# A recurrent kernel's loop body: ten chunks of eight steps instead of one

## The chip, the cores and the metric

The kernel runs on one core of one Trainium2 chip. Its time is the device time in microseconds (us) of one execution. Three executions before the change took 6550.01, 6552.28 and 6560.67 us; the median is 6552.28.

## What is computed

The input `x` has 4 sequences of 512 steps with 512 features, `cond` 4 vectors of 512. Four layers follow each other, each added to its input:

```
x = x + oscillator(cond, cond, x)       # 512 steps, RK4, tanh(q) @ coupling.T in each stage
x = x + gru(cond, x)                    # 512 steps, GRU cell
x = x + attention(x, cond)              # 16 heads, norm with scale and shift from cond
x = x + transformer_block(x, cond)      # attention and MLP
```

The first two are recurrences. One oscillator step has four dependent stages; in each, `dq = q - q**3/3 - p + drive + tanh(q) @ coupling.T + bias`, and the next stage starts from `q + h*dq`. A GRU step is

```
gi = x_t @ W_ih + b_ih ;  gh = h @ W_hh + b_hh
r, z = sigmoid(i_r + h_r), sigmoid(i_z + h_z)
n = tanh(i_n + r*h_n) ;   h = (1 - z)*n + z*h
```

## The kernel before

State vectors are held transposed: 128 partitions, 16 columns (4 groups of features by 4 sequences). Weights are split into two float16 parts, so a product is a few small matmuls of a 128 x 128 weight block with 4 to 32 columns. Each of these loads its own weights first.

The two recurrences run together. The 512 steps are cut into 64 chunks of CH = 8. While the oscillator is at step t, the GRU is at step t - 16, two chunks behind, and the products of the GRU's inputs (`x_t @ W_ih`) are made for a whole chunk at a time, one eighth in each step. So chunk 0 has the oscillator alone, chunk 1 also the input products, chunks 2 to 63 have all three, and two tail chunks finish the GRU.

Each engine has a program of its own for a step, and semaphores order them. In stage s of a step:

- ACT writes tanh(q) in float16 in two halves (L266), then tanh(q) in float32 (L270) and q squared (L274).
- DVE makes the low part of tanh (L414), the cube (L420), and puts the rest of the derivative beside the product (L428).
- TensorE multiplies the coupling's low part (`pe_low`, L165, 16 matmuls) and high part (`pe_high`, L187, 16 matmuls), and fills in GRU products (L198, 96 per step) and input products (L210, 18 per step).
- DVE adds up (L436, two halves), which gives the next stage's q. After the fourth stage it clips (L472).
- POOL keeps the linear part of the derivative (L290, L293) and updates the output rows (L317, L348).

Once per step DVE makes the next step's drive (L441); it is its first instruction of a step and waits for none of the other engines. Once per chunk, in its first step, ACT copies the 12 blocks of input gates out of PSUM (L246).

All four engines call the same generator `chunks` (L480), which lays out the 8 steps of a chunk and repeats them. Chunks 0 and 1 are written out in the program, chunks 2 to 63 are one loop with a register counter, so each engine jumps back at the end of a chunk, 61 times; the two tail chunks are written out again. A step of this loop holds 242 matmuls and as many weight loads on TensorE. The later layers stand behind this phase and are not touched.

Of the kernel before, what the change touches and what calls it, by code (L numbers as in the profile page):

```python
# [12 lines left out]
CH = 8  # L13
LAG = 2 * CH
NCH = T // CH
G3 = 3 * K
WSCALE = 256.0
DT, EPS_P, ALPHA, BETA, CLAMP = 0.01, 0.08, 0.7, 0.8, 20.0
# [53 lines left out]
def recurrence(nc, ctx, sems, phase_block, XT, q0, coupling, bias0, w_ih, w_hh, b_ih, b_hh, hn_bias, x, later):  # L72

    def sb(name, shape, dt=F32):
        return ctx.enter_context(nc.sbuf_tensor(name, shape, dt))
# [12 lines left out]
    biasq = sb("biasq", [P, S])  # L88
    gib, bhh = sb("gib", [P, G3]), sb("bhh", [P, G3])

# [63 lines left out]

    gru_list = [(m, k, w) for w in (1, 0) for m in range(G3) for k in range(K)]
    gi_list = [(m, w, x, k) for m in range(G3) for w, x in ((0, 0), (0, 1), (1, 0)) for k in range(K)]
    GRU_AFTER = (32, 36, 28, 0)
# [212 lines left out]
    def gru_gates(z, j, xs):  # L370

        c = sets[z]
        gi = lambda a, b: GI[:, ds(j, 1), a * S:b * S].rearrange("p o c -> p (o c)")
        pg = PG[:, 0:G3 * 8].rearrange("p (m c) -> p m c", c=8)
        v3 = lambda x: x.rearrange("p (m b) -> p m b", b=B)
# [104 lines left out]
    def chunks(eng, step):  # L480
        def chunk(c, osc, gi, gru):
            for i in range(CH):
                step(i % 2, c, i, osc, gru, c if gru and i == 0 else None, gi)
        chunk(0, True, False, False)
        chunk(1, True, True, False)
        yield
        with eng.Fori(2, NCH) as c:
            chunk(c, True, True, True)
        chunk(NCH, False, True, True)
        chunk(NCH + 1, False, False, True)  # L490
        yield
# [16 lines left out]
    @block.tensor  # L508
    def _(pe):
        pe.wait_ge(wdone, 3)  # L510
        pe.wait_ge(w_free, 3)
        for _ in chunks(pe, lambda z, c, j, o, g, x, gi: pe_step(z, c, j, o, g, gi)):
            pass

    @block.scalar
    def _(act):

        nc.scalar.wait_ge(init, 1)
        nc.scalar.activation(warm[:, 1:2], warm[:, 0:1], ACT.Sigmoid)
        for _ in chunks(act, lambda z, c, j, o, g, x, gi: act_step(z, c * CH + j, o, g, x)):  # L520
            pass
        gru_candidate(0)

    @block.gpsimd
    def _(pool):
        pool.wait_ge(sets[1]["p_ready"], 1)
        pool_start_linear(1, 6)
        for _ in chunks(pool, lambda z, c, j, o, g, x, gi: pool_step(z, c * CH + j, o, g)):
            pass
# [1158 lines left out]
```

## Time and profile before

| | us |
|---|---|
| median of three runs | 6552.28 |
| the profiled execution | 6592.32 |
| its span | 6590.5 |
| oscillator and GRU loop, first step of chunk 2 to last step of chunk 63 | 158.2 to 3997.0 |
| TensorE busy, share of the span | 86% |
| VectorE (DVE) busy | 59% |
| ScalarE (ACT) busy | 39% |
| GpSimd (POOL) busy | 35% |

The profile is one execution; times in it are us from the start of the span. PE is TensorE's matmuls, PEld its weight loads, which overlap the matmuls. An idle time has a releaser: the instruction of another engine that ended it, or "issue", where the profile shows nothing the engine waited for. Matmul ends are modelled, so a gap between weight loads is a surer sign of a stall than a matmul's length.

### The profile page before, as it was taken

To read this page: it belongs to the slowest core of one execution; us is meant where nothing else is said; L and a number is where in the kernel's file an instruction comes from. 1 tells how busy PE (TensorE), PEld (TensorE's weight loads), DVE (VectorE), ACT (ScalarE), POOL (GpSimd) and SP (SyncE) were. 2 spreads that over 40 slices of the span, in tenths; PEclk is the share of its full clock that TensorE was granted. 3 is DMA by queue.
4 is the path that set the end of the run, shared out by engine and by line. 5 is a ranking of instruction groups with operands and counts; after the bars stand their busy time and mean duration, and the time that the engine had idled before them with its cause. 6 is when DMAs were issued, how large, how long until landed. Compare 5 with 4: busy or idle time off the path is not lost. (4 is left out here: it accounts for less than half of the span.)

```text
span 6590.5 us, 323755 instructions
## 1 busy us (share of the span) xinstructions
PE 5654.1 (86%) x135392; PEld 4441.8 (67%) x135392; DVE 3883.8 (59%) x18227; ACT 2550.0 (39%) x12703; POOL 2323.5 (35%) x7530
## 2 busy tenths in 40 slices
PE   4988988988988889889889887667776999999599
PEld 4888888888888888888888886222223555555244
DVE  5655656666656556556656554555653777777633
ACT  2434434444444344344434442333431555555311
POOL 3444444444444444444444442000001333333300
PEclk9999999999999999999999999788886999999799
DMA  2000000000000000000000000000001444443200
GB/s 111 5 4 5 4 4 4 5 4 5 4 5 4 4 5 4 4 4 4 5 4 4 5 4 3 20 20 12 11 17 58 81 84 80 84 84 66 69 13 13
DMA packets 329598, 153.03 MB, mean 23 GB/s; under 512 B 281136, under 2 KB 318000, under 8 KB 327216
## 3 DMA queue, kind: packets, MB, share of 16 engines
q1 hardware_dynamic: 328368, 133.41, 9.0%
q8 instruction: 1165, 19.09, 1.2%
q14 instruction: 65, 0.53, 0.0%
HBM read 49.46 MB, written 4.19 MB: 8 GB/s over the span
## 5 line engine op out<-in xcount | busy, mean ns | idle before, releaser
L165 PE MATMUL osc<-tanh_parts,coupling_lo 128*128 128x4 f16 x32768 | 1194.7, 166 | 401.5 <-issue 278.2
L165 PEld LDWEIGHTS osc<-tanh_parts,coupling_lo 128*128 128x128 f16 x32768 | 1048.1, 104 | 452.2 <-issue 359.8
L266 ACT ACTIVATE tanh_parts<-q 128x8 f16<-128x8 f32 x3072 | 527.5, 207 | 1897.6 <-DVE q L436 1897.3
L187 PE MATMUL osc<-tanh_parts,coupling_hi 128*128 128x8 f16 x32768 | 1194.6, 168 | 54.4 <-issue 27.8
L187 PEld LDWEIGHTS osc<-tanh_parts,coupling_hi 128*128 128x128 f16 x32768 | 1044.6, 104 | 95.2 <-DVE tanh_parts L414 45.0
L436 DVE TENSOR_REDUCE q<-osc 128x8 f32<-128x24 f32 x3072 | 483.6, 182 | 829.1 <-PE osc L187 812.3
L198 PE MATMUL gates<-h_parts,w_hh_lo 128*128 128x8 f16 x24576 | 807.5, 168 | 36.6 <-DVE h_parts L367 35.5
L198 PE MATMUL gates<-h_parts,w_hh_hi 128*128 128x8 f16 x24576 | 807.9, 168 | 10.7 <-issue 9.0
L198 PEld LDWEIGHTS gates<-h_parts,w_hh_lo 128*128 128x128 f16 x24576 | 734.6, 104 | 38.9 <-DVE h_parts L367 37.0
L198 PEld LDWEIGHTS gates<-h_parts,w_hh_hi 128*128 128x128 f16 x24576 | 739.3, 104 | 15.0 <-issue 14.8
L290 POOL TENSOR_TENSOR linear_part<-q,coef 128x64 f32<-128x64 f32 (+2 forms) x1536 | 445.7, 290 | 852.2 <-DVE q L436 554.4
L414 DVE TENSOR_TENSOR tanh_parts<-tanh,tanh_parts 128x16 f16<-128x16 f32 x2048 | 457.6, 223 | 447.0 <-ACT tanh L270 393.6
L293 POOL TENSOR_TENSOR linear<-linear,linear_part 128x64 f32<-128x64 f32 (+2 forms) x1536 | 444.3, 289 | 120.2
L428 DVE TENSOR_TENSOR osc<-linear,cube 128x16 f32<-128x16 f32 x2048 | 449.1, 219 | 36.9 <-POOL linear L304 0.3
L420 DVE SCALAR_TENSOR_TENSOR cube<-sq,q 128x16 f32<-128x16 f32 x2048 | 431.8, 211 | 0.0
L274 ACT ACTIVATE sq<-q 128x16 f32<-128x16 f32 x2048 | 408.4, 199 | 0.0
L329 POOL TENSOR_SCALAR p_state<-p_new 128x16 f32<-128x16 f32 x512 | 102.2, 200 | 801.4 <-DVE p_new L460 801.4
L270 ACT ACTIVATE tanh<-q 128x16 f32<-128x16 f32 x1536 | 306.7, 200 | 0.0
L210 PE MATMUL gi<-x_lo,w_ih_hi 128*128 (+1 forms) x3072 | 275.7, 188 | 15.2 <-issue 7.7
L282 ACT ACTIVATE rz<-s 128x32 f32<-128x32 f32 x512 | 117.4, 229 | 431.4 <-DVE s L383 431.4
L266 ACT ACTIVATE tanh_parts<-q_raw 128x8 f16<-128x8 f32 x1024 | 204.4, 201 | 138.1 <-DVE q_raw L563 61.1
L1508 DVE TENSOR_REDUCE l_negmax<-l_pa 128x1 f32<-128x512 f32 x256 | 173.8, 691 | 140.2 <-PE l_pa L1360 139.8
(243 smaller groups left out, 10319.4 us busy)
## 6 DMA issues: line engine op xcount, KB each, us to landing
l_w_head<-in_qkv_w SPq DMA_DIRECT2D x48, 256.0 KB, 3.5
l_stage<-in_w SPq DMA_DIRECT2D x8, 1024.0 KB, 5.3
l_q_stack<-l_more_prob SPq DMA_DIRECT2D x192, 32.0 KB, 1.8
l_k_stack<-l_more_prob SPq DMA_DIRECT2D x192, 32.0 KB, 1.9
l_ada_w<-in_ada_w SPq DMA_DIRECT2D x1, 6144.0 KB, 17.3
x_time_major<-in_x SPq DMA_DIRECT2D x1, 4096.0 KB, 12.4
l_w_head<-in_out_w SPq DMA_DIRECT2D x16, 256.0 KB, 4.6
l_probT<-l_prob_parts SPq DMA_TRANSPOSE x256, 3.1
```

The costliest lines, as they stand in the source:

```text
L165: nc.tensor.matmul(OUT[h][:, 0, col:col + B], C[1][:, k, m * P:(m + 1) * P], TX[s % 2][:, k, 0:B], start=start, stop=False, skip_group_che ...
L187: r = nc.tensor.matmul(OUT[h][:, :, col:col + B], C[0][:, k, m * P:(m + 1) * P], TX[s % 2][:, k, :].rearrange("p (t b) -> p t b", t=2), st ...
L198: r = nc.tensor.matmul(PG[:, m * 8:m * 8 + 8], WH[w][:, k, m * P:(m + 1) * P], HX[:, k, :], start=(n == 0), stop=(n == len(gru_list) - 1), ...
L266: nc.scalar.activation(TX[s % 2][:, a:b, 0:B], kcols(q, a, b).rearrange("p (k b) -> p k b", b=B), ACT.Tanh, scale=1 / held).then_inc(c["hi ...
L270: nc.scalar.activation(T32[:, :], q[:, :], ACT.Tanh, scale=1 / held).then_inc(c["t32_ready"], 1)
L274: nc.scalar.activation(SQ[:, :], Q[s][z][:, :], ACT.Square, scale=(WSCALE / 3 / held ** 3) ** 0.5).then_inc(c["sq_ready"], 1)
L290: nc.gpsimd.tensor_tensor(PART[:, first:5, :], wide(q[:, :]), COEF[n][:, first:5, :], ALU.mult).then_inc(sets[z]["lin"], 1)
L293: nc.gpsimd.tensor_tensor(LIN[z][:, first:5, :], LIN[z][:, first:5, :], PART[:, first:5, :], ALU.add).then_inc(sets[z]["lin"], 1)
L414: nc.vector.tensor_tensor(TX[s % 2][:, :, B:2 * B], T32[:, :].rearrange("p (k b) -> p k b", b=B), TX[s % 2][:, :, 0:B], ALU.subtract).then ...
L420: stt(CUBE[:, :], SQ[:, :], rate, Q[s][z][:, :], ALU.subtract, ALU.mult).then_inc(c["cube_done"], 1)
L428: nc.vector.tensor_tensor(PRE, LIN[z][:, s, :].rearrange("p (h x) -> p h x", h=2), halves(CUBE), ALU.subtract).then_inc(c["pre_ready"], 1)
L436: nc.vector.tensor_reduce(kcols(out, *half[i]), TERMS[i], AX.X, ALU.add).then_inc(c["q_ready"], 1)
```

## The change

The chunks of the loop are regrouped. Chunks 2 and 3 are written out, as chunks 0 and 1 already are, and the loop over the other 60 chunks has six passes with ten chunks written out in its body. The chunk number, which sets addresses and the value of some waits, becomes `n * 10 + (4 + c)` with the loop's counter n.

```
+PEEL, BODY = 4, 10
...
         chunk(0, True, False, False)
         chunk(1, True, True, False)
         yield
-        with eng.Fori(2, NCH) as c:
+        for c in range(2, PEEL):
             chunk(c, True, True, True)
+        with eng.Fori(0, (NCH - PEEL) // BODY) as n:
+            for c in range(BODY):
+                chunk(n * BODY + (PEEL + c), True, True, True)
         chunk(NCH, False, True, True)
         chunk(NCH + 1, False, False, True)
         yield
```

TensorE's program at the end of the loop body before: the last stage of step 7, the last input products, the loop's counter and the jump back; behind them the first tail chunk's GRU products.

```order
L165 MATMUL osc<-tanh_parts,coupling_lo 128x4 x16
L187 MATMUL osc<-tanh_parts,coupling_hi 128x2x4 x16
L210 MATMUL gi<-x_lo,w_ih_hi 128x32 x2
L210 MATMUL gi<-x_hi,w_ih_lo 128x32 x4
L210 MATMUL gi<-x_hi,w_ih_hi 128x32 x4
L210 MATMUL gi<-x_lo,w_ih_hi 128x32 x4
L210 MATMUL gi<-x_hi,w_ih_lo 128x32 x4
L487 REGISTER_ALU
L487 COMPARE_AND_BRANCH
L198 MATMUL gates<-h_parts,w_hh_lo 128x8 x48
```

The same place now, between the first and the second chunk of the new body (lines stand one lower in the new file):

```order
L211 MATMUL gi<-x_lo,w_ih_hi 128x32 x2
L211 MATMUL gi<-x_hi,w_ih_lo 128x32 x4
L211 MATMUL gi<-x_hi,w_ih_hi 128x32 x4
L211 MATMUL gi<-x_lo,w_ih_hi 128x32 x4
L211 MATMUL gi<-x_hi,w_ih_lo 128x32 x4
L166 MATMUL osc<-tanh_parts,coupling_lo 128x4 x16
L188 MATMUL osc<-tanh_parts,coupling_hi 128x2x4 x16
L199 MATMUL gates<-h_parts,w_hh_lo 128x8 x32
```

Counter and jump are gone from here; the next chunk's first stage stands directly behind. They come once, at the end of the tenth chunk.

DVE's program at the end of a chunk before, with the last sum, the clipping and the jump back:

```order
L436 TENSOR_REDUCE q_raw<-osc 128x8
L390 TENSOR_TENSOR m<-m,gi 128x16
L436 TENSOR_REDUCE q_raw<-osc 128x8
L472 TENSOR_SCALAR q_0<-q_raw 128x16
L487 REGISTER_ALU
L487 COMPARE_AND_BRANCH
```

And now, within the body (`ISA` is the register work for the drive's address):

```order
L437 TENSOR_REDUCE q_raw<-osc 128x8
L391 TENSOR_TENSOR m<-m,gi 128x16
L437 TENSOR_REDUCE q_raw<-osc 128x8
L473 TENSOR_SCALAR q_0<-q_raw 128x16
L442 ISA
L442 SCALAR_TENSOR_TENSOR drive<-x_time_major,biasq 128x16
L360 TENSOR_TENSOR on<-one_minus_z,nn 128x16
```

Here too the next step's first instruction follows directly. Every chunk's instructions are otherwise the same in kind, number and order.

## Rows read from the trace of the kernel before

**Rows 1.** The page: the span and the busy times.
```profile
span 6590.5 us, 323755 instructions
...
PE 5654.1 (86%) x135392; PEld 4441.8 (67%) x135392; DVE 3883.8 (59%) x18227; ACT 2550.0 (39%) x12703; POOL 2323.5 (35%) x7530
```
**Rows 2.** Timeline of DVE, L441, first pass and jump: start, us, instruction, [idle, releaser].
```profile
158.22 0.22 DVE L441 SCALAR_TENSOR_TENSOR drive<-x_time_major,biasq 128x16 f32<-128x16 f32 x1 [0.27 <-issue]
165.20 0.17 DVE L441 SCALAR_TENSOR_TENSOR drive<-x_time_major,biasq 128x16 f32<-128x16 f32 x1
...
207.64 0.17 DVE L441 SCALAR_TENSOR_TENSOR drive<-x_time_major,biasq 128x16 f32<-128x16 f32 x1
215.18 0.18 DVE L441 SCALAR_TENSOR_TENSOR drive<-x_time_major,biasq 128x16 f32<-128x16 f32 x1 [0.43 <-issue]
225.69 0.17 DVE L441 SCALAR_TENSOR_TENSOR drive<-x_time_major,biasq 128x16 f32<-128x16 f32 x1
```
**Rows 3.** Timeline of DVE, L441: chunk 12, and the last step of chunk 63.
```profile
775.85 0.18 DVE L441 SCALAR_TENSOR_TENSOR drive<-x_time_major,biasq 128x16 f32<-128x16 f32 x1 [0.35 <-issue]
786.77 0.18 DVE L441 SCALAR_TENSOR_TENSOR drive<-x_time_major,biasq 128x16 f32<-128x16 f32 x1
794.93 0.18 DVE L441 SCALAR_TENSOR_TENSOR drive<-x_time_major,biasq 128x16 f32<-128x16 f32 x1
...
823.43 0.18 DVE L441 SCALAR_TENSOR_TENSOR drive<-x_time_major,biasq 128x16 f32<-128x16 f32 x1
830.82 0.17 DVE L441 SCALAR_TENSOR_TENSOR drive<-x_time_major,biasq 128x16 f32<-128x16 f32 x1
838.29 0.18 DVE L441 SCALAR_TENSOR_TENSOR drive<-x_time_major,biasq 128x16 f32<-128x16 f32 x1 [0.35 <-issue]
...
3997.01 0.17 DVE L441 SCALAR_TENSOR_TENSOR drive<-x_time_major,biasq 128x16 f32<-128x16 f32 x1
```
**Rows 4.** Timeline of TensorE's weight loads around the first jump back.
```profile
214.21 0.18 PEld L210 LDWEIGHTS gi<-x_hi,w_ih_lo 128*128 128x128 f16 x4
218.00 0.51 PEld L165 LDWEIGHTS osc<-tanh_parts,coupling_lo 128*128 128x128 f16 x16 [3.61 <-issue]
...
220.89 0.13 PEld L165 LDWEIGHTS osc<-tanh_parts,coupling_lo 128*128 128x128 f16 x2 [0.72 <-issue]
```
**Rows 5.** Timeline of ACT and DVE around the same jump.
```profile
214.48 0.21 ACT L266 ACTIVATE tanh_parts<-q_raw 128x8 f16<-128x8 f32 x1 [0.20 <-DVE q_raw L436]
214.58 0.17 DVE L472 TENSOR_SCALAR q<-q_raw 128x16 f32<-128x16 f32 x1
...
215.36 0.30 DVE L414 TENSOR_TENSOR tanh_parts<-tanh,tanh_parts 128x16 f16<-128x16 f32 x1
...
218.92 0.33 DVE L436 TENSOR_REDUCE q<-osc 128x8 f32<-128x24 f32 x2 [2.79 <-PE osc L187]
```
**Rows 6.** Waits of TensorE, 214.5 to 3997: us in total, times, longest.
```profile
PE osc L165 <- issue: 278.2, 185, 3.8
PE osc L187 <- issue: 27.8, 97, 0.6
PE gates L198 <- issue: 9.0, 37, 0.4
PE gi L210 <- issue: 7.7, 24, 0.4
```
**Rows 7.** DMA queues, first 158 to 218, then 218 to 3946: packets, MB, share.
```profile
q8 instruction: 16, 0.26, 1.9%
q14 instruction: 5, 0.04, 0.2%
...
q8 instruction: 1020, 16.71, 1.9%
```
**Rows 8.** Busy time of each engine in chunk 12's stretch, then clock, DMA.
```profile
775.85:838.29 62.44, 55.86 (x1936) 54.05 (x1936) 37.30 (x248) 24.98 (x173) 28.89 (x113) 1.00 0.02 4
```
**Rows 9.** Line 246: count, shortest, median, longest in ns, first and last start.
```profile
L246 ACT ACTIVATE gi<-gi,gib x768: 264/278/363, 158.4 to 4048.3; 128x32 f32<-128x32 f32 x192
```

## What the change is predicted to do

> **What bounds the kernel now.** I read four views, in this order. First the page: TensorE is busy for 86% of a 6590.5 us span [rows 1], but that is an average over three stages. The change touches only the recurrence, whose steps can be told apart by one DVE instruction that runs exactly once in each of the 512 steps (L441, which makes the drive of the next step). So the second view is the start times of L441.
>
> The first pass of the loop is chunk 2, and it is entered by falling in from the code above. Its steps start at 158.22, 165.20 and so on to 207.64 and 215.18 [rows 2]: from the second to the last of its eight steps (207.64 - 165.20) / 6 = 7.07 us each. The next step, the first one after the loop has jumped back, lasts 225.69 - 215.18 = 10.51 us. A pass in the middle of the loop shows the same: 775.85 to 838.29 is 62.44 us, where eight steps of 7.07 would be 56.58 [rows 3]. Over all of it: from 215.18 to the start of the last step at 3997.01 lie 487 steps, of which 61 follow a jump back. 3781.83 - 487 x 7.073 = 337 us are beyond the undisturbed pace, **5.53 us per jump back**.
>
> The third view, TensorE's weight loads around the jump, says who is late. The last load of the pass begins at 214.21, the next at 218.00, with 3.61 us idle that the profile puts on "issue", that is, on nothing it can name; 0.72 us of the same kind come at 220.89, in the middle of a block of 16 loads [rows 4]. ACT has delivered the first tanh half at 214.48 + 0.21 and DVE the low parts by 215.66, and DVE's reduction then waits for TensorE's product for 2.79 us [rows 5]. So neither data nor a semaphore is missing.
>
> The fourth view is the waits of TensorE in the loop after the first pass: 278.2 + 27.8 + 9.0 + 7.7 = 322.7 us of "issue" [rows 6]; for the first pass (158.2 to 214.5) the same view holds no row at all. And the DMA queues say what the engine waits for: in 218 to 3946, 60 passes, the queue of kind "instruction" moved 1020 packets and 16.71 MB, 17 packets of 16 KB per pass [rows 7]. TensorE reads its own program again in every pass. The other queue of that kind, q14, moved 5 packets of 8 KB during the first pass and has no row afterwards: the programs of DVE, ACT and POOL stay where they are once the loop runs.
>
> A page of the Trainium skill describes this: "Runtime: NRT & Kernel Launch", section "Instruction fetch mechanics", says that the instruction memory prefetches in sequence, and that a taken branch to a target outside the pages it holds stalls until the target's page has been fetched. The trace agrees: 3.61 us at the jump, none in the pass that was fallen into.
>
> **The change, part by part.** The same 64 chunks and two tail chunks run in the same order, with the same instructions and waits per step. Chunks 2 and 3 are written out, and 60 chunks go in six passes of ten. Jumps back fall from 61 to 5.
>
> *56 jumps back removed.* The ceiling of what one gives is the 5.53 us above. But not all of it belongs to the jump. About 3.5 is the stall at the jump itself; the remaining 2.0 are smaller stalls in the following steps. Those of the first two steps of a pass (775.85 to 786.77 is 10.92 us, and to 794.93 another 8.16) belong to the restart. Yet the later steps are still not clean: from 794.93 to 830.82 [rows 3], five steps, 7.178 us each, 0.105 over the pace. In a straight run of eighty steps I expect that 0.105 to stay, since it shows no sign of fading: the last of those five steps, 823.43 to 830.82, is 7.39 us. So a chunk without a jump costs 56.58 + 8 x 0.105 = 57.4 us, and a removed jump gives 5.53 - 0.84 = 4.69 us: 56 x 4.69 = **263 us**.
>
> The bounds of this term: with no stall left in straight code, as in the first pass, 56 x 5.53 = 310 us. With every step as slow as that 7.39 us one (0.317 over), 5.53 - 8 x 0.317 = 2.99, 56 x 2.99 = 167 us. I take the 0.105 because it comes from five consecutive steps of a pass whose length (62.44) is near the mean (8 x 7.073 + 5.53 = 62.1).
>
> The same section of the skill says that crossing from one block of instructions to the next is mostly hidden in straight code. By that rule the sum would be the 310 us. The first pass agrees with it; the 0.72 us at 220.89 and the slow later steps do not.
>
> *Five jumps that become dearer.* With ten chunks in the body, DVE, ACT and POOL no longer keep their loops: they too must fetch the target. Today their jump costs little (0.43 us of issue on DVE, [rows 2]). How long their fetch takes no row shows; the nearest is TensorE's 3.61. If they fetch side by side with it, DVE, whose last instruction of the pass ends at 214.75, resumes at 218.36 rather than 215.18, and its low parts of tanh, 0.48 us later by the distance of L441's start to L414's end, come at 218.84. TensorE asks for them after its first 16 loads, 218.00 + 0.51 = 218.51: 0.3 us late. Five times that is under 2 us. If instead the fetches came one after the other, 5 x 3.61 = 18 us; below nothing it can't be, since the five jumps' TensorE stalls are already counted as they are. I take 2.
>
> *What they stream in between.* Three more engines read code throughout. In the first pass they did just that (the 5 packets of q14) and TensorE had no issue wait. Nothing is charged for it.
>
> *Register work.* The chunk number is now a register times ten plus a constant instead of a register. TensorE has 9 register instructions per chunk either way, the loop's own now once in ten chunks; on the others the count is the same to one. So nothing.
>
> *Clock.* The pass shown ran at a granted clock of 1.00, which is the 2.4 GHz level, with its stalls in [rows 8]; there is nothing to gain there.
>
> The sum is 263 - 2 = 261 us. The profiled execution took 6592.3 us, so it would come to 6331. The median of the unprofiled runs is 40 us lower, 6552.3; taking the same 261 off gives **6291 us**. Should all 40 us be the profiler's lengthening of the 61 stalls (0.66 each), the unprofiled gain would be 261 - 56 x 0.66 = 224, 6328 us; that is inside the range.
>
> **Rivals.**
>
> *Straight code is free.* All 56 x 5.53 less 2 comes back: 6552.3 - 308 = 6244 us. For it: seven steps of the first pass at 7.07, no wait. Against: that pass followed sixteen steps without GRU work, in which TensorE asked for instructions more slowly; later passes run with small stalls to their end.
>
> *Fetch at the limit.* TensorE uses up a 16 KB packet every 62.1 / 17 = 3.7 us or less, and the restart shows a fetch taking about as long. With three more readers on the way, most fetches come late and every step is like the 7.39 us one: gain 167 - 18 = 149, 6403 us. For it: TensorE waited at L187, L198 and L210 too, 158 times [rows 6], which are places within a step. Against: those 158 waits are only 44.5 us over 61 passes.
>
> *The other engines lose their loops, and the time is longer than before.* DVE, ACT and POOL execute 586 instructions per chunk. At no more than 16.71 MB / 60 / 3872 = 72 bytes each (TensorE's count per pass, two per weight load, 1936 loads in [rows 8]) that is 42 KB, about five packets of 8 KB per chunk. DVE is in the chain of every stage. If each packet stops the chain for TensorE's 3.6 us, a chunk pays 18 us and gains 4.69: 60 x 13.3 is about 800 us more, 7350 us. It decides from 0.9 us per packet on; below that the kernel is faster. Against: the first pass, in which q14 fetched and no step exceeded 7.07 us. The three together use one packet in 11 us, much longer than a fetch.
>
> *The time is not the jump's.* The first step of each chunk has work that the others do not: 12 copies of the input gates on ACT, 768 in 64 chunks [rows 9]. If this is what makes the step 10.5 us long, it comes in every chunk of the new body as well and the time stays at 6552 us. Against: the first pass has the same work (its first copy is at 158.4) and its first step is 6.98 us.
>
> **How the numbers follow.** 6291 us gets 0.55, 6244 us 0.18, 6403 us 0.18, no change 0.04, slower 0.05. The range goes from just below the full gain, 6240, to near the limit case, 6390. A change below 0.2%, 13 us, cannot be told from none. So faster is 0.91, same 0.04 and slower 0.05.
>
> **What the new profile would show.** Start times of L441 (a line or so lower in the new file) should be 7.07 to 7.2 us apart, with a step of 10 to 11 us only five times, 575 us or so apart. TensorE's issue waits should fall from 323 us to some 70. The instruction queue of TensorE should move about as many packets as now, and q14 have packets all through the loop. A wait called "issue" on DVE, ACT or POOL at the five jumps, of about 3 us, would show the second term. Steps of 7.4 us throughout would mean the limit case, waits of DVE within steps the slower one, and a long first step in every chunk would refute the whole.

## The result and the profile after

The change takes 6330.45 us (6329.23 to 6337.93, 4 runs) against 6551.81 us before on the same footing: a ratio of 0.9662, 95% interval [0.9645, 0.9679], 221 us less. The forecast was 6291 us with a range from 6240 to 6390: the direction and the mechanism came out, the size was 39 us off, and where those 39 us are is the subject of the first experiment.

The page of the changed kernel, span, busy times and the two instruction queues, to be read against [rows 1]:

```profile
span 6327.6 us, 323051 instructions
...
PE 5647.4 (89%) x135392; PEld 4441.5 (70%) x135392; DVE 3882.0 (61%) x18227; ACT 2549.9 (40%) x12703; POOL 2327.5 (37%) x7530
...
q8 instruction: 1065, 17.45, 1.2%
q14 instruction: 424, 3.47, 0.2%
```

Each engine executes as many instructions that count as busy as before, and the busy times hardly move; what has left is idle time. Now the timeline of DVE with the line that opens each step, L442 in the new file, to be read against [rows 2, 3]: the first step of chunk 2; the last step of a pass and the three steps behind it; the last step of chunk 63.

```profile
157.66 0.18 DVE L442 SCALAR_TENSOR_TENSOR drive<-x_time_major,biasq 128x16 f32<-128x16 f32 x1
...
839.21 0.17 DVE L442 SCALAR_TENSOR_TENSOR drive<-x_time_major,biasq 128x16 f32<-128x16 f32 x1
850.33 0.17 DVE L442 SCALAR_TENSOR_TENSOR drive<-x_time_major,biasq 128x16 f32<-128x16 f32 x1 [3.88 <-issue]
860.28 0.17 DVE L442 SCALAR_TENSOR_TENSOR drive<-x_time_major,biasq 128x16 f32<-128x16 f32 x1
868.00 0.17 DVE L442 SCALAR_TENSOR_TENSOR drive<-x_time_major,biasq 128x16 f32<-128x16 f32 x1
...
3736.78 0.17 DVE L442 SCALAR_TENSOR_TENSOR drive<-x_time_major,biasq 128x16 f32<-128x16 f32 x1
```

The 495 steps take 3579.12 us where they took 3838.78, 259.7 us less. At the pace of 7.073 us they would take 3501.1, so 78.0 us are still lost. A jump back shows as three long steps, the last one of a pass and the two behind it: 868.00 - 839.21 = 28.79, 7.6 us over three steps at the pace. By the same view the five jumps lose 7.6, 5.4, 7.7, 6.9 and 7.7 us, 35.3 together or 7.05 each. The 61 jumps of the kernel before lose 4.96 each by this view. The other 42.7 us are spread over 480 steps, 0.089 each.

The timeline around that jump, which answers to [rows 4, 5]:

```profile
849.88 0.21 ACT L267 ACTIVATE tanh_parts<-q_raw 128x8 f16<-128x8 f32 x1 [3.90 <-issue]
850.03 0.32 POOL L291 TENSOR_TENSOR linear_part<-q,coef 128x64 f32<-128x64 f32 x1 [4.00 <-issue]
...
850.73 0.51 PEld L166 LDWEIGHTS osc<-tanh_parts,coupling_lo 128*128 128x128 f16 x16 [4.63 <-ACT tanh_parts L267]
...
854.09 0.58 PEld L199 LDWEIGHTS gates<-h_parts,w_hh_lo 128*128 128x128 f16 x19 [2.08 <-issue]
```

All four engines now stand on issue together, 3.9 to 4.0 us on ACT, POOL and DVE. TensorE's own stall is no longer what is seen: it resumes when ACT's tanh arrives, 4.63 us after its last load. A second stall on issue of 2.08 us follows, where before it was 0.72 [rows 4].

TensorE's waits in the loop, against the 322.7 us of [rows 6]:

```profile
PE osc L166 <- ACT tanh_parts L267: 24.7, 26, 4.8
PE gates L199 <- issue: 21.1, 48, 2.0
PE osc L166 <- issue: 9.9, 21, 4.5
PE gi L211 <- issue: 4.3, 14, 0.4
PE osc L188 <- issue: 4.0, 19, 0.4
```

39.3 us of issue are left, and 24.7 us are waits for ACT, mostly at the five jumps.

### The profile page after: what moved, and what is told of

Same layout as the page of the kernel before. It is cut to its first block and busy times, and to the rows that moved or that the text cites. A ratio compares the mean times of both kernels' runs of the same rounds, so it can differ in the third digit from the quotient of the medians.

```text
span 6327.6 us, 323051 instructions
## 1 busy us (share of the span) xinstructions
PE 5647.4 (89%) x135392; PEld 4441.5 (70%) x135392; DVE 3882.0 (61%) x18227; ACT 2549.9 (40%) x12703; POOL 2327.5 (37%) x7530
## 5 line engine op out<-in xcount | busy, mean ns | idle before, releaser
L188 PE MATMUL osc<-tanh_parts,coupling_hi 128*128 128x8 f16 x32768 | 1178.8, 168 | 35.8 <-issue 4.0
L199 PE MATMUL gates<-h_parts,w_hh_lo 128*128 128x8 f16 x24576 | 810.8, 168 | 45.0 <-DVE h_parts L368 35.3
```

The costliest lines, as they stand in the source:

```text
L188: r = nc.tensor.matmul(OUT[h][:, :, col:col + B], C[0][:, k, m * P:(m + 1) * P], TX[s % 2][:, k, :].rearrange("p (t b) -> p t b", t=2), st ...
L199: r = nc.tensor.matmul(PG[:, m * 8:m * 8 + 8], WH[w][:, k, m * P:(m + 1) * P], HX[:, k, :], start=(n == 0), stop=(n == len(gru_list) - 1), ...
```

## The experiments

The kernel before took 6552 us at first and 6568, 6585 and 6564 us in the three later sessions, so each version is compared by its ratio to the runs of before in its own session.

**e1. The kernel before, profiled again** (no edit).

> The kernel before, unchanged, profiled once more. The profiled execution the prediction read took 6592.3 us, 40 us over the median of the runs. Theory A (the 40 us lie in the stalls after the 61 jumps back, 0.66 us each): the loop, from the first step of chunk 2 to the last of chunk 63, is about 40 us shorter than the 3838.8 us of the first profile, so about 3800, and a jump back costs about 4.9 us instead of 5.5; the stages behind the loop keep 2593 us. Rival B (the 40 us lie in the later layers): the loop is 3839 us again and what is behind it is 40 us shorter, about 2553 us.

This execution took 6560.04 us. Its first and last L441 in the loop, and TensorE's waits:

```profile
157.95 0.22 DVE L441 SCALAR_TENSOR_TENSOR drive<-x_time_major,biasq 128x16 f32<-128x16 f32 x1 [0.27 <-issue]
...
3969.90 0.17 DVE L441 SCALAR_TENSOR_TENSOR drive<-x_time_major,biasq 128x16 f32<-128x16 f32 x1
```

```profile
PE osc L165 <- issue: 268.7, 152, 3.8
PE osc L187 <- issue: 26.9, 79, 0.6
PE gi L210 <- issue: 4.7, 16, 0.4
PE gates L198 <- issue: 3.7, 15, 0.4
```

The loop takes 3811.95 us, 26.8 less than in the profile that the prediction read; what follows it 2588.3 against 2593.4. So of the 32 us between the two executions 27 lie in the loop, as theory A said. A jump costs 5.09 us here instead of 5.53. But it is hardly the jump's own stall that is shorter (the longest is 3.8 us in both): there are 262 waits instead of 343 [rows 6]. The start times of L441 over all passes say where: the three steps around a jump lose 4.84 us instead of 4.96, and each of the five steps behind them, the third to seventh of a pass, loses 0.051 us over the pace instead of 0.115. That is 19 of the 27 us. And this profiled execution lies 8 us under the median of its session, 6568, so being profiled does not lengthen an execution by itself.

**e2. Ten chunks on TensorE alone.**

```
+        body = BODY if eng is nc.tensor else 1
-        with eng.Fori(0, (NCH - PEEL) // BODY) as n:
-            for c in range(BODY):
-                chunk(n * BODY + (PEEL + c), True, True, True)
+        with eng.Fori(0, (NCH - PEEL) // body) as n:
+            for c in range(body):
+                chunk(n * body + (PEEL + c), True, True, True)
```

> Only TensorE gets the body of ten chunks; ACT, DVE and POOL loop over one chunk. Theory A (the gain is TensorE's own refetch after the jump, and the other three, which lose their resident loops in the change, only cost): all of the gain, and the five jumps a little cheaper, since the others stay resident: 6310 to 6328 us against 6330 of the change. Rival B (part of the gain comes from the other engines' jumps): slower than the change, 6350 or more.

6505.76 us, ratio 0.9907 [0.9891, 0.9924]: only 63 us gained, against theory A as it stood. The waits of DVE and of TensorE, and the queue q14 from 300 to 3700:

```profile
DVE drive L442 <- issue: 194.5, 60, 3.8
```

```profile
PE osc L188 <- DVE tanh_parts L415: 172.3, 56, 3.4
```

```profile
q14 instruction: 281, 2.30, 0.2%
```

TensorE's stalls are left at its five jumps only, but it waits for DVE, and DVE stands on issue after each of its own jumps. ACT and POOL have no wait on issue here. DVE's body is one chunk as before, where it paid 0.43 us a jump [rows 2] and q14 was silent [rows 7]; now q14 fetches throughout. What differs for DVE is that two more chunks stand ahead of the loop and that the chunk number is now the counter plus four (e8 does without the second). So a loop body may or may not stay loaded by where it lies, and the theory became: each engine whose body doesn't stay pays at its jump, side by side with the others, and the last one to resume sets the price.

**e3. Ten chunks on ACT, DVE and POOL, one on TensorE.**

```
+        body = 1 if eng is nc.tensor else BODY
```

> Only ACT, DVE and POOL get the body of ten chunks; TensorE jumps back after each chunk as before. Theory A: no gain, 6550 to 6570 us, the five jumps of the others costing at most some us each beside TensorE's 61. Rival B (each engine's jump takes its share): the complement of e2, 6340 to 6500 us. Rival C (three engines that stream their code take TensorE's fetches their time): over 6580 us.

6577.08 us, ratio 1.0008 [0.9999, 1.0018]. Waits of TensorE, then of DVE:

```profile
PE osc L166 <- issue: 176.1, 73, 3.6
PE gates L199 <- issue: 123.4, 126, 2.3
```

```profile
DVE drive L442 <- issue: 16.6, 6, 3.5
```

No gain, as expected, though the time lies 7 us above the expected range: with TensorE's 59 jumps in place, its stalls are there. Two jumps fewer alone should have given 10 us, so some 10 to 20 us (an estimate from the ratio's interval) are left for the five jumps of the three others, for the code that they now read throughout, and for the new place of TensorE's loop. Rival C's time over 6580 us is not reached, but so small a cost is not excluded.

**e4. No loop on any engine.**

```
-        with eng.Fori(0, (NCH - PEEL) // BODY) as n:
-            for c in range(BODY):
-                chunk(n * BODY + (PEEL + c), True, True, True)
+        for c in range(PEEL, NCH):
+            chunk(c, True, True, True)
```

> All 60 chunks written out on all engines, no jump at all. Theory A: the five jumps that are left cost about 7 us each in the profile of the change (first step after the jump about 11.2 us, second 8 to 10, where 7.07 is the pace), so 5 x 7 = 35 us less than the change: about 6295 us, with no step over 8.1 us. Rival D (long straight code lets TensorE's prefetch fall behind more and more, each step nearing 7.4 us): no gain over the change, 6330 us or more.

6277.55 us, ratio 0.9554 [0.9538, 0.957]. TensorE's waits on issue:

```profile
PE gates L199 <- issue: 6.0, 20, 0.5
PE osc L166 <- issue: 4.9, 19, 0.5
PE osc L188 <- issue: 4.7, 17, 0.5
PE gi L211 <- issue: 3.5, 11, 0.5
```

Better than the 6295 expected. Straight code does not fall behind over 3500 us: rival D falls. In all, the 495 steps are 31 us over the pace, 0.063 each, and no wait of TensorE exceeds 0.5 us.

**e5. Ten chunks on TensorE alone, the other loops where they were.**

```
+        if eng is nc.tensor:
+            for c in range(2, PEEL):
+                chunk(c, True, True, True)
+            with eng.Fori(0, (NCH - PEEL) // BODY) as n:
+                for c in range(BODY):
+                    chunk(n * BODY + (PEEL + c), True, True, True)
+        else:
+            with eng.Fori(2, NCH) as c:
+                chunk(c, True, True, True)
```

> As the run in which only TensorE got the body of ten chunks, but ACT, DVE and POOL loop over chunks 2 to 63 exactly as before, so that their loop bodies lie where they lay in the kernel before. In that earlier run (63 us gain instead of the 220 expected) DVE stood 3.8 us on issue after each of its jumps and fetched code all through the loop. Theory A1 (every engine whose loop body does not stay loaded pays a stall at its jump, side by side with the others; DVE had lost its place only because the two chunks more in front shifted its body): DVE's issue wait is back to 0.4 us, no q14 packets in the loop, and the time is that of the change or up to 25 us below (the ratio to before 0.962 to 0.967). Rival B1 (engines that jump every chunk while TensorE does not are slow in themselves): ratio near 0.99 again.

6317.05 us, ratio 0.9597 [0.9581, 0.9613]. Waits of DVE, then of TensorE; behind them the only instruction queue with packets from 300 to 3700, and the starts of L442 around the first jump of TensorE:

```profile
DVE drive L442 <- issue: 21.7, 62, 0.4
```

```profile
PE osc L166 <- issue: 24.5, 17, 4.4
PE gates L199 <- issue: 14.0, 30, 2.0
```

```profile
q8 instruction: 907, 14.86, 1.9%
```

```profile
836.05 0.17 DVE L442 SCALAR_TENSOR_TENSOR drive<-x_time_major,biasq 128x16 f32<-128x16 f32 x1
843.52 0.18 DVE L442 SCALAR_TENSOR_TENSOR drive<-x_time_major,biasq 128x16 f32<-128x16 f32 x1 [0.35 <-issue]
855.50 0.17 DVE L442 SCALAR_TENSOR_TENSOR drive<-x_time_major,biasq 128x16 f32<-128x16 f32 x1
862.94 0.18 DVE L442 SCALAR_TENSOR_TENSOR drive<-x_time_major,biasq 128x16 f32<-128x16 f32 x1
```

Two chunks' shift of the other three loops is worth a ratio of 0.9907 against 0.9597. This tells the theories apart: DVE's refetch accounts for e2's missing gain, and the gain of the change is TensorE's refetch, so long as no other engine takes its place. The gain is a little larger than the expected ratio of 0.962 to 0.967.

The last rows say more. Only TensorE refetches here, and yet 862.94 - 836.05 = 26.89 us is 5.7 us over three steps at the pace; the five jumps lose 6.21 us each, where the change lost 7.05 and the 61 jumps of before 4.96. In the later profile of the change (e9) its five jumps lose 6.38. So most of what makes a jump dearer in the new loop is TensorE's own, with a second stall of 2.0 us in the GRU products as in the change; the other three engines add 0.2 to 0.8 us.

**e6. TensorE's chunks all written out, the others as in e5.**

```
+        if eng is nc.tensor:
+            for c in range(2, NCH):
+                chunk(c, True, True, True)
+        else:
+            with eng.Fori(2, NCH) as c:
+                chunk(c, True, True, True)
```

> TensorE's chunks 2 to 63 all written out; ACT, DVE and POOL loop as before. Theory A1: no engine has a stall at a jump that ends later than its data, so the time is that of the version without any loop (ratio to before 0.955) or a few us better, since TensorE's fetches have the queues to themselves: ratio 0.952 to 0.957, TensorE's issue waits in the loop under 25 us. Rival B1: 0.98 or more.

6271.79 us, ratio 0.9529 [0.9513, 0.9545], as expected. TensorE's waits on issue are 6.0 us in the whole loop.

**e7. Jumps that lead nowhere else.**

```
             for c in range(BODY):
-                chunk(n * BODY + (PEEL + c), True, True, True)
+                if eng is nc.tensor:
+                    with eng.Fori(0, 1) as once:
+                        chunk(n * BODY + (PEEL + c), True, True, True)
+                else:
+                    chunk(n * BODY + (PEEL + c), True, True, True)
```

> The change, but on TensorE each of the ten chunks of the body stands in a loop of its own that runs once: a counter, a jump forward to the next instruction and a jump back that is not taken, 60 of each more. Theory A (the price is the fetch of a target that is not loaded): the time of the change, at most 60 x 0.4 = 24 us more for the extra instructions. Rival E (the branch instruction itself empties TensorE's queue and costs the 3.5 us, wherever it goes): the gain is gone, the time of the kernel before.

6324.58 us, ratio 0.9606 [0.959, 0.9622]. TensorE's waits:

```profile
PE osc L166 <- ACT tanh_parts L267: 23.6, 25, 4.4
PE gates L199 <- issue: 19.0, 48, 2.1
PE osc L166 <- issue: 8.0, 17, 4.2
```

These are nearly the waits of the change, row by row. The trace shows 60 more counters and 60 more branches that fall through (a jump to the next instruction has no record), and they cost nothing that can be seen. So rival E falls for a branch that is not taken. A jump of TensorE that is taken to a loaded place was not run. On DVE there is such a pair: the same loop pays 0.4 us per jump where q14 is silent (e5) and 3.3 us in the mean where it fetches (e8).

**e8. One chunk per pass, shifted by two chunks.**

```
-        with eng.Fori(2, NCH) as c:
+        for c in range(2, PEEL):
+            chunk(c, True, True, True)
+        with eng.Fori(PEEL, NCH) as c:
             chunk(c, True, True, True)
```

> One chunk in the loop body as before, but chunks 2 and 3 written out on all engines, so the loop starts two chunks later in each program: 59 jumps instead of 61. Theory A1: DVE's body no longer stays loaded, its stall of some 3.8 us starts 0.5 us later than TensorE's 3.6 us and lies beside it; a jump gets 0.5 to 2 us dearer: 20 to 110 us slower than before, less 2 x 5 us. Rival F (stalls of two engines at one jump add up): 59 x 3.5 = 200 us slower. Rival G (the place of the body is of no matter): 10 us faster than before.

6584.90 us, ratio 1.0002 [0.9993, 1.0012]. Waits of DVE, then of TensorE:

```profile
DVE drive L442 <- issue: 193.1, 59, 3.5
```

```profile
PE osc L166 <- issue: 197.2, 64, 3.9
PE gates L199 <- issue: 94.2, 120, 1.9
```

Both engines stand for 2.9 to 3.9 us at each of the 59 jumps, and the time is that of before. The stalls lie side by side (rival F, 200 us slower, falls). Theory A1's price was too high as well, 10 us slower at the least: two jumps fewer should have given 10 us, so DVE's stall beside TensorE's costs about 10 us over 59 jumps, 0.2 us each. That is an estimate, with some 7 us of noise, and TensorE's own loop lies elsewhere too.

**e9 and e10. The change and e6 on one chip** (no new edit), and **e11, a body of two chunks** (`body = 2` on all engines, 29 jumps).

> The change, unchanged, beside the kernel before and the two versions below on one chip. The kernel before took 6552, 6568 and 6585 us in three sessions, versions with few or no jumps 6272 to 6330. Theory H (what differs between sessions is how long a fetch takes, so it weighs on the 61 jumps of before and hardly on the change): 6325 to 6340 us, whatever the kernel before takes here. Rival J (sessions differ by a common factor): the ratio 0.966 again.

6320.14 us, ratio 0.9628 [0.9614, 0.9643]. The nine runs of before beside it lie between 6554.94 and 6577.86, the five of the change between 6317.28 and 6323.87. The expected 6325 to 6340 was missed by 5 us; the ratio moved from 0.9662, so a common factor (rival J) is hardly it. That the price of a fetch is what varies fits the wider spread of before, but these runs don't isolate it.

> TensorE's chunks 2 to 63 written out, the other three engines looping as before, beside the change on one chip. By the traces so far the change still loses 35 us at its five jumps and some 25 us to small issue waits, and this version only 62 x 0.3 us on DVE: 6268 to 6278 us, 52 to 62 us below the change. If the earlier distance was a matter of session: under 30 us below it.

6272.05 us, ratio 0.9555 [0.9541, 0.9569]: 48 us below the change on the same chip, 4 short of what was expected. This is the fastest version. TensorE's waits on issue in its loop:

```profile
PE gi L211 <- issue: 2.7, 13, 0.5
PE gates L199 <- issue: 1.9, 8, 0.4
PE osc L188 <- issue: 1.6, 6, 0.5
PE osc L166 <- issue: 1.6, 6, 0.5
```

7.8 us, where e4 on the same chip had 19.1. The two differ in whether the other engines loop over loaded code or stream theirs. In time they do not differ beyond the noise (ratios 0.9555 and 0.9554).

> Chunks 2 and 3 written out, then 30 passes of two chunks: 29 jumps on all engines. Theory A (time is that of straight code plus a price per jump): without a jump 6277 us; with five jumps 6330, some 7 us of it per jump, the rest in small waits; so 29 x (5.1 to 7.1) above 6277 to 6290, that is 6425 to 6496 us. Rival K (what counts is how much straight code stands between jumps, with most of the gain only in long bodies): over 6510 us.

6444.29 us, ratio 0.9819 [0.9804, 0.9834], inside theory A's range: (6444.3 - 6277.6) / 29 = 5.7 us per jump over e4. The time rises with the number of jumps, and rival K's 6510 us is not reached. The price of a jump is not one number, though: by the same subtraction it is 8.5 us for the five jumps of the change (e9) and 4.7 for the 61 of before, where the other engines' loops stay loaded.

## Why the prediction was right, and where it was off

*What bounds the loop.* Right. TensorE refetches its program after each jump back. e5 against e3 shows that it is TensorE's jump that counts, e7 that a branch which is not taken is free, e4 and e11 that the time rises with the jumps.

*56 jumps at 4.69 us, 263 us.* Right in the profiled executions: the loop lost 259.7 us where 261 in all were forecast, and the profiled execution came to 6329.55 us where the working gave 6331. That the sum fits so well is in part luck: the five jumps lost some 9 us more than was reckoned, and the 480 steps between them 8 us less (0.089 per step instead of 0.105). The prediction took 0.105 from one pass of the profiled 6592 us and said that it shows no sign of fading. The same steps of a pass lose 0.051 in e1, and straight steps lost 0.065 in the later profile of the change (e9), 0.063 in e4 and 0.048 in e10. So small losses do stay, but how large they are changes from one execution to the next, and TensorE's waits on issue make up only 7.8 of e10's 24 us over the pace. That the other engines' streaming makes part of the waits is suggested by e4's 19.1 us against 7.8 in e10 and 6.0 in e6, one profile each.

*Five jumps that become dearer, 2 us.* The mechanism is there: side by side, and seen on DVE, ACT and POOL, whose fetch now ends last for TensorE (4.63 us). But something else made the jumps dear. By the prediction a jump's three steps would lose 4.69 + 0.3 and 3 x 0.105, 5.3 us; they lost 7.05 here and 6.38 in e9's profile, and already 6.21 in e5, where the three other engines keep their loops. So the others add 1 to 4 us over the five jumps, about the 2 that were taken, and some 6 us are TensorE's own: the prediction let its jump cost in the new loop what it costs in the old. Why it costs more there stays open. Its second stall is 2.0 us instead of 0.72, but e3, which has that too and jumps to the same chunk in a body of one chunk, loses 5.25, and e11, where all four engines miss after two chunks, 5.38. So the long body seems to matter, and no run isolates it.

*Taking the 261 us off the median.* This is the step that went wrong, and it holds most of the 39 us. The profile of before lost 337 us in its loop and was 40 us over the median, so a median run loses about 297 (an estimate that puts all 40 us in the loop; e1 found 27 of 32 there). Taking off 261 leaves room for 36 us of losses. But by the prediction's own terms what stays is 480 steps at 0.105 and five jumps at 5.3 us, 77 in all, and the change lost 78.0: some 33 us more in the steps and 9 more in the jumps than the 6291 us left room for.

The surplus of the first profile over the median lies mostly in the later steps of each pass (e1), and these are the very losses that were said to stay, so it could not be taken off with the jumps. The prediction had an alternative, 6328 us, in which a removed jump gives less than 4.69 because the profiler lengthens the stalls. The measured 6330.45 is 2 us from it, but for another reason: the profiled execution of e1 lies 8 us under its session's median and that of the change within 1 us of its own, and by e1 a removed jump still gives 5.09 - 8 x 0.051 = 4.68 us. What makes fetches later in one execution than in another stays open, and so does why the change's straight steps lose more (0.089 and 0.065) than the later steps of a pass in e1.

*Rivals.* Straight code that is free (6244) was too good for the change, and is nearly reached when TensorE alone is written out (6272). Fetch at its limit (6403) did not come: 39 us of issue waits in the whole loop. The slower case is refuted by the change itself and by e3, in which the three engines stream and the time is that of before, but its neighbour is real: in e2 one engine of the three lost its loop and 157 of the 220 us. Work of the chunk's first step is refuted by the change: every chunk still has it, and steps over 9 us come at the five jumps alone.

*Signs.* Steps near 7.07 us (three in four lie between 7.0 and 7.25), five long ones 577 to 582 us apart, packets of q14 through the loop and some 4 us of issue on the other engines at the jumps were all there. TensorE's issue waits fell to 39 us, not 70, because 25 us of waiting now show as waits for ACT.

## What to carry to other kernels

A wait on "issue" right behind a loop's end, with packets on an instruction queue in every pass, was here the engine reading its own program again. Where you see it, count the jumps, multiply by the stall and by what follows it, and unroll the engine whose body is too long to stay loaded. Leave the short loops of the others alone: their jump was cheap only while their body stayed loaded, and two chunks of code put ahead of DVE's loop ended that. When a profile is slower than the median, find out where its surplus lies before taking a gain from it to the median, and whether the time you arrive at still has room for the losses that you said would stay.

## What the runs showed of the hardware that was not expected

- The same DVE loop body pays up to 0.4 us per jump in one place and up to 3.8 us in another, two chunks further on (e5: 21.7 us in 62 waits; e2 and e8: 194.5 in 60 and 193.1 in 59).
- Refetches of several engines at one jump hardly add up: with DVE and TensorE both stalled, a jump costs some 0.2 us more than with TensorE alone (e8, an estimate); with all four, 0.2 to 0.8 us more (7.05 in the change and 6.38 in e9, against 6.21 in e5).
- A branch that is not taken has no visible price on TensorE (60 more in e7).
- A jump back of TensorE costs 4.96 us in a body of one chunk and 6.21 in one of ten, with the other engines' code loaded in both (before, e5). The reason is open.
- In e9's session the kernel with 61 jumps ran 23 us apart in nine executions, the one with five 7 us in five; in the first session it was 11 and 9 us in four each, without the profiled 6592.32.
